# Six PSUM banks, counted anew in each block, for a recommendation tower's NOT, AND and OR products

### What is the reference?

```python
e = stack([tbl_f[ids[:, f]] for f in range(8)], axis=1)         # (2048, 8, 1024)
t = tanh(relu(e[:, [2, 3]] @ Wn1 + bn1) @ Wn2 + bn2)             # NOT, 1024 -> 1024 -> 1024
iv = e with fields 2 and 3 replaced by t
def pair_fuse(pairs, W1, b1, W2, b2):
    v = concatenate([iv[:, pairs[:, 0]], iv[:, pairs[:, 1]]], axis=-1)   # 2048 wide
    return relu(v @ W1 + b1) @ W2 + b2
and_out = pair_fuse([[0, 1], [2, 3]], Wa1, ba1, Wa2, ba2)
or_out = pair_fuse([[4, 5]], Wo1, bo1, Wo2, bo2)
z = (and_out.sum(1) + or_out.sum(1) + iv[:, fields in no pair].sum(1)) / count
h = concatenate([z, dense_ctx], axis=1)                          # 1040 wide
h = relu(h @ W_top1 + b_top1); h = relu(h @ W_top2 + b_top2)
y = h @ W_top3
```

### Which lines change?

`mm` has six PSUM banks instead of four. The products of NOT, AND and OR take bank n % 6, where n counts from 0 in each block (in OR's top products from 8 on), because the number of products of a block is no multiple of six. The waits follow: product n of a block waits, from n = 6 on, for product n - 6; products 1 to 5 wait for the whole block before, and product 0 for all but its last product. The folded products at the start keep four banks. OR has its own constants. ScalarE and VectorE read the banks under the new numbers.

```diff
--- before.py
+++ after.py
@@ -43,6 +43,7 @@
 
 
 RING = 4
+BANKS = 6
 G_FOLD = 2 * KT
 G_NOT = NOTS * 2 * KT
 G_AND = AND_PAIRS * KT + MT1
@@ -224,7 +225,7 @@
         sums = [wt_area[:, 2, :], wt_area[:, 3, :]]
         wt1ds, dens = side[0:D, 0, :], side[0:D, 1, :]
 
-        mm = ctx.enter_context(nc.psum_tensor("mm", [P, RING, BLOCK], fp32))
+        mm = ctx.enter_context(nc.psum_tensor("mm", [P, BANKS, BLOCK], fp32))
         tl = ctx.enter_context(nc.psum_tensor("tl", [P, 2, BLOCK], fp32))
 
 
@@ -640,6 +641,10 @@
                     last.then_inc(tl_full, 1)
 
 
+            def bank_free(i, per, first, n):
+
+                pe.wait_ge(act_freed, i * per + (first + (n - BANKS + 1 if n >= BANKS else min(n, 1) - 1)))
+
             def not_block(i):
                 for j in range(NOTS):
                     for t in range(RT):
@@ -647,9 +652,9 @@
                     if j == 0:
                         pe.wait_ge(lo_done, IN_N2)
                     for m in range(KT):
-                        g = G0_NOT + j * 2 * KT + m
-                        pe.wait_ge(act_freed, i * G_NOT + (g - RING + 1))
-                        products(mm[:, g % RING, :],
+                        n = j * 2 * KT + m
+                        bank_free(i, G_NOT, G0_NOT, n)
+                        products(mm[:, n % BANKS, :],
                                  [(lambda h, k=k: W_not[:, m, h, k * P:(k + 1) * P],
                                    lambda h, k=k: X[:, j, h, k, :]) for k in range(KT)]).then_inc(mm_full, 1)
                     if j == 0:
@@ -660,9 +665,9 @@
 
                     for bt in range(RT):
                         for nh in range(2):
-                            g = G0_NOT + j * 2 * KT + KT + 2 * bt + nh
-                            pe.wait_ge(act_freed, i * G_NOT + (g - RING + 1))
-                            products(mm[:, g % RING, :],
+                            n = j * 2 * KT + KT + 2 * bt + nh
+                            bank_free(i, G_NOT, G0_NOT, n)
+                            products(mm[:, n % BANKS, :],
                                      [(lambda h, k=k: Hb[:, h, k, bt * P:(bt + 1) * P],
                                        lambda h, k=k: W_not[:, KT + k, h, nh * HALF:(nh + 1) * HALF])
                                       for k in range(KT)],
@@ -705,18 +710,18 @@
                         for q in range(2):
                             pe.wait_ge(next_turned[q], i * uses(NEXT_LAST[q]) + 16)
                     for m in range(KT):
-                        g = G0_AND + pair * KT + m
+                        n = pair * KT + m
                         pe.wait_ge(slice_in[m], 16)
-                        pe.wait_ge(act_freed, i * G_AND + (g - RING + 1))
-                        pair_group(g % RING, m, 2 * pair, vectors_whole if pair and m == 0 else None).then_inc(mm_full, 1)
+                        bank_free(i, G_AND, G0_AND, n)
+                        pair_group(n % BANKS, m, 2 * pair, vectors_whole if pair and m == 0 else None).then_inc(mm_full, 1)
 
                 def sums_split(k):
                     pe.wait_ge(h_split, i * (2 * KT) + (SPLIT_NOT + KT + k + 1))
 
                 for m in range(MT1):
-                    g = G0_AND + AND_PAIRS * KT + m
-                    pe.wait_ge(act_freed, i * G_AND + (g - RING + 1))
-                    top_group(g % RING, m, Fs, Hb, None if m else sums_split).then_inc(mm_full, 1)
+                    n = AND_PAIRS * KT + m
+                    bank_free(i, G_AND, G0_AND, n)
+                    top_group(n % BANKS, m, Fs, Hb, None if m else sums_split).then_inc(mm_full, 1)
 
 
             for q in range(2):
@@ -727,12 +732,12 @@
 
                 for m in range(KT):
                     pe.wait_ge(slice_in[m], 32)
-                    if m < RING:
-                        pe.wait_ge(act_freed, G0_OR - RING + m + 1)
-                        pe.wait_ge(dve_freed, i * (2 * MT1) + (MT1 + m + 1))
+                    if m < BANKS:
+                        pe.wait_ge(act_freed, G0_OR - (m == 0))
+                        pe.wait_ge(dve_freed, i * (2 * MT1) + ((m + RING if m < RING else m - RING + 2) + 1))
                     else:
-                        pe.wait_ge(act_freed, i * KT + (G0_OR + m - RING + 1))
-                    pair_group(m % RING, m, 0).then_inc(mm_full, 1)
+                        pe.wait_ge(act_freed, i * KT + (G0_OR + m - BANKS + 1))
+                    pair_group(m % BANKS, m, 0).then_inc(mm_full, 1)
                 pe.wait_ge(rem_turned, i * 16 + 16)
                 pe.wait_ge(dense_in, i * 16 + 16)
                 pe.wait_ge(top_in, 32)
@@ -745,11 +750,11 @@
                         def or_split(k):
                             pe.wait_ge(h_split, i * KT + (SPLIT_AND + k + 1))
 
-                        if n < RING:
-                            pe.wait_ge(act_freed, i * KT + (G0_OR + KT - RING + n + 1))
+                        if n < BANKS:
+                            pe.wait_ge(act_freed, i * KT + (G0_OR + n + 3))
                         else:
-                            pe.wait_ge(dve_freed, i * (2 * MT1) + (2 * MT1 + n - RING + 1))
-                        top_group(n % RING, m, weights, x, or_split if n == 1 else None).then_inc(mm_full, 1)
+                            pe.wait_ge(dve_freed, i * (2 * MT1) + (2 * MT1 + n - BANKS + 1))
+                        top_group((KT + n) % BANKS, m, weights, x, or_split if n == 1 else None).then_inc(mm_full, 1)
                         if q:
                             pe.wait_ge(tl_freed, i * T_OR + max(m, 1))
                             pe.matmul(tl[:, m % 2, :], wt1ds[:, m * P:(m + 1) * P], dens,
@@ -862,7 +867,7 @@
 
                         act.wait_ge(h_split, i * (NOTS * KT) + max(j * KT + m, 1))
                         for dst in (Hb[:, 0, m, :], tmp[:, m % 2, :]):
-                            last_one = A(dst, mm[:, g % RING, :], ACT.Relu, bias=b_not[:, j, m:m + 1],
+                            last_one = A(dst, mm[:, (j * 2 * KT + m) % BANKS, :], ACT.Relu, bias=b_not[:, j, m:m + 1],
                                          scale=u[:, V_NOT1 + j:V_NOT1 + j + 1])
                         last_one.then_inc(act_freed, 1)
                         if m == 4:
@@ -881,7 +886,7 @@
                             n = 2 * bt + nh
                             g = G0_NOT + j * 2 * KT + KT + n
                             act.wait_ge(biased, i * (NOTS * KT) + (j * KT + n + 1))
-                            A(t_out[:, bt % 2, nh * HALF:(nh + 1) * HALF], mm[:, g % RING, :],
+                            A(t_out[:, bt % 2, nh * HALF:(nh + 1) * HALF], mm[:, (g - G0_NOT) % BANKS, :],
                               ACT.Tanh).then_inc(act_freed, 1)
                             if n == 0 and not final:
                                 take_next(RT - 1)
@@ -920,14 +925,14 @@
                         after(h_split, i * (2 * KT) + (SPLIT_NOT + pair * KT + m - 1))
                         dsts = ((Hb[:, 0, m, :],) if pair == 0 else ()) + (tmp[:, m % 2, :],)
                         for dst in dsts:
-                            last = A(dst, mm[:, g % RING, :], ACT.Relu, bias=b_pair[:, bass.ds(i, 1), m],
+                            last = A(dst, mm[:, (pair * KT + m) % BANKS, :], ACT.Relu, bias=b_pair[:, bass.ds(i, 1), m],
                                      scale=u_pair[:, bass.ds(i, 1), m])
                         last.then_inc(act_freed, 1)
                 act.wait_ge(and_out, i * 16 + 16)
                 for m in range(MT1):
                     g = G0_AND + AND_PAIRS * KT + m
                     after(mm_full, i * G_AND + (g + 1))
-                    A(acc[:, m, :], mm[:, g % RING, :], ACT.Copy,
+                    A(acc[:, m, :], mm[:, (AND_PAIRS * KT + m) % BANKS, :], ACT.Copy,
                       scale=top_pair[:, bass.ds(i + 1, 1)]).then_inc(act_freed, 1)
                 split_row(R_AND - 1)
                 act.wait_ge(act_freed, i * G_AND + (G0_AND + G_AND))
@@ -952,7 +957,7 @@
                         act.wait_ge(y_ready, i + 1)
                     after(h_split, i * KT + (SPLIT_AND + m - 1))
                     for dst in (Hb[:, 0, m, :], tmp[:, m % 2, :]):
-                        last = A(dst, mm[:, m % RING, :], ACT.Relu, bias=b_pair[:, bass.ds(i, 1), m],
+                        last = A(dst, mm[:, m % BANKS, :], ACT.Relu, bias=b_pair[:, bass.ds(i, 1), m],
                                  scale=u_pair[:, bass.ds(i, 1), m])
                     last.then_inc(act_freed, 1)
                     if m % 2:
@@ -1310,7 +1315,7 @@
                             n = 2 * bt + nh
                             g = G0_NOT + j * 2 * KT + KT + n
                             dve.wait_ge(mm_full, i * G_NOT + (g + 1))
-                            V.scalar_tensor_tensor(out=mm[:, g % RING, :], in0=mm[:, g % RING, :],
+                            V.scalar_tensor_tensor(out=mm[:, (g - G0_NOT) % BANKS, :], in0=mm[:, (g - G0_NOT) % BANKS, :],
```

(2 more changed lines are left out.)

### What does the profiler show before the change?

How to read it: one execution, slowest core, us unless ns; L and a number is a source line. 1 busy time by engine, 2 the same in 40 slices (tenths; PEclk the granted TensorE clock), 3 DMA queues, 4 the chain that set the end, 5 groups by cost and what they waited for, 6 DMA issues and landing times.

```text
span 2178.8 us, 26260 instructions
## 1 busy us (share of the span) xinstructions
PE 2100.4 (96%) x9264; PEld 942.3 (43%) x9264; DVE 1020.0 (47%) x1298; ACT 539.6 (25%) x637; POOL 616.2 (28%) x585
## 2 busy tenths in 40 slices
PE   7999999898999994999999999999999999999999
PEld 3454444343444441444444444444444444344443
DVE  8646746656566555456455545645641201212112
ACT  1653313223223131221132122122211111121111
POOL 0013323223232332543454254345421100101101
PEclk9989999999999997999999999999999999999999
DMA  8347697675875898764377467447854623515315
GB/s 330 103 159 222 196 249 209 196 212 184 269 205 185 272 248 227 208 136 117 108 149 154 81 145 164 87 125 162 234 196 122 125 69 64 119 39 106 97 34 91
DMA packets 413652, 348.46 MB, mean 160 GB/s; under 512 B 358856, under 2 KB 359112, under 8 KB 405532
## 3 DMA queue, kind: packets, MB, share of 16 engines
q1 hardware_dynamic: 332060, 168.74, 34.1%
q0 software_dynamic: 76032, 155.34, 24.2%
q10 hardware_dynamic: 5504, 23.63, 2.8%
HBM read 339.05 MB, written 50.42 MB: 179 GB/s over the span
## 4 chain that ended last, share of the span: by engine, by line
PE 65%; DMA 17%; DVE 9%; issue 6%; ACT 1%; POOL 0%; DVEq 0%; POOLq 0%; SPq 0%; ACTq 0%
PE mm L619 58%; DMA side<-in_table,stage 10%; DMA rows<-in_table,stage 5%; PE mm L629 5%; DVE piece L1109 3%; PE tl L761 1%; DVE part_max L1109 1%; DVE few L1109 1%; PE tl L755 1%; DMA Wt<-t_rows,stage 1%; DVE X L1272 1%; DMA X<-Wt 1%; DVE Hb L1225 1%; DMA X<-in_w2ta 0%; PE tl L766 0%
## 5 line engine op out<-in xcount | busy, mean ns | idle before, releaser
L619 PE MATMUL mm<-X,W 128*128 128x512 f16 x6144 | 1342.7, 382 | 48.6 <-DMA X<-Wt 29.4
L619 PEld LDWEIGHTS mm<-X,W 128*128 128x128 f16 x6144 | 603.0, 98 | 787.5 <-issue 49.4
L619 PE MATMUL mm<-W,Hb 128*128 128x512 f16 x1536 | 333.5, 380 | 5.5 <-ACT acc L884 4.3
L442 POOL DMA_INDIRECT rows<-in_table,stage x160 | 171.6, 1073 | 532.7 <-DVE X L1189 143.8
L1225 DVE TENSOR_TENSOR Hb<-tmp,Hb 128x512 f16<-128x512 f32 x128 | 88.3, 691 | 353.5 <-ACT tmp L955 312.3
L619 PEld LDWEIGHTS mm<-W,Hb 128*128 128x128 f16 x1536 | 149.9, 98 | 187.8 <-ACT acc L884 5.5
L442 POOL DMA_INDIRECT side<-in_table,stage x128 | 138.8, 1084 | 213.8 <-DVE piece L1109 183.2
L619 PE MATMUL mm<-Hb,Fw 128*128 128x512 f16 x768 | 169.2, 380 | 0.2 <-DVE Hb L1406 0.2
L1109 DVE TENSOR_REDUCE piece<-side 128x1 f32<-128x1024 f32 x56 | 68.2, 1218 | 163.4 <-DMA side<-in_table,stage 163.2
L884 ACT ACTIVATE acc<-mm 128x512 f32<-128x512 f32 x64 | 38.2, 597 | 387.4 <-DVE mm L1313 387.4
L1243 DVE SCALAR_TENSOR_TENSOR Wt<-side,few,Wt 128x1024 f32<-128x1024 f32 x80 | 102.8, 1285 | 45.6 <-DMA side<-in_table,stage 40.4
(11 more groups left out here) (182 smaller groups left out, 1355.7 us busy)
## 6 DMA issues: line engine op xcount, KB each, us to landing
X<-in_pair_w SPq DMA_DIRECT2D x16, 1024.0 KB, 9.7
pair_split<-X SPq DMA_DIRECT2D x16, 1024.0 KB
t_rows<-acc ACTq DMA_DIRECT2D x32, 512.0 KB
W<-pair_split SPq DMA_DIRECT2D x16, 1024.0 KB, 8.5
W<-in_wn SPq DMA_DIRECT2D x2, 4096.0 KB, 18.7
rem_split<-rows SPq DMA_DIRECT2D x12, 512.0 KB, 5.1
X<-in_w2ta SPq DMA_DIRECT2D x8, 512.0 KB, 10.8
X<-in_w2to SPq DMA_DIRECT2D x8, 512.0 KB, 3.3
```

What stands on the lines that cost most here:

```text
L442: return pool.indirect_dma_start(dst, None, source, bass.IndirectOffsetOnAxis(ap=index, axis=0), bounds_check=bound, oob_is_err=False)
L619: last = pe.matmul(bank, a(pa), b(pb), start=(n == 0), stop=(n == 3 * len(pairs) - 1))
```

### What were the times without the change?

| | before |
|---|---|
| median of 3 runs | 2179.25 us (2169.46 to 2183.45) |
| profiled execution | 2180.57 us, span 2178.8 us |
| TensorE busy | 2100.4 us (96%), mean granted clock 0.985 |
| VectorE, ScalarE, GpSimd busy | 1020.0, 539.6, 616.2 us |
| DMA | 348.46 MB, mean 160 GB/s |
| NOT stage, by TensorE's products | 132.8 to 832.8 us |
| AND stage | from 862.1 us |

### What did the forecast say?

The prediction took TensorE, 96% busy, as the bound. Block starts 31 us plus clock 3 us minus 10 us saved gave 24 us, less a little absorbed by AND's inputs: +23 us, 2202 us, range 2190 to 2213.

### What happened to the run time?

Slower: a run takes 3.2% more time than it did.

| | before | after |
|---|---|---|
| median of 4 runs each | 2179.43 us (2169.46 to 2183.45) | 2265.47 us (2233.52 to 2277.01) |
| ratio | | 1.0316, 95%: 1.0221 to 1.0412 |
| span of the profiled execution | 2178.8 us | 2275.2 us |
| TensorE busy | 2100.4 us | 2112.4 us |
| mean granted clock | 0.985 | 0.965 |

In that trace all of the loss lies in NOT: AND's first product starts 97.2 us later, and the span is 96.4 us longer. TensorE is busy 12.0 us longer with the same matmuls, at a lower mean clock; the rest is idle time.

What follows compares the result with a forecast made beforehand.

Steps and rivals of the forecast that it cites:

- nothing to gain or lose outside NOT: In AND and OR: TensorE waits nowhere for a bank and evictions follow products within about a microsecond, so nothing changes.
- what the block start costs by itself: At three block starts: product 0 waits for product 30, and each start loses two products, 10.4 us, 31 us in all.
- credit of 10 us for waits saved inside the block: Inside NOT's blocks: six banks give two more products of slack, saving 10 us of 11.7 us of waits, clock included.
- the prediction's 9.2 us: At the block starts of the kernel before: TensorE's waits for banks, 2.6 + 5.5 + 1.1 us of 20.9 us.
- the 3 us for the clock: At the two block starts that waited less before: longer idle lowers TensorE's clock, adding 3 us.
- The gathers do not speed up meanwhile: In NOT: the gathers VectorE works through, which pace the tanh activations that free banks, get no faster during the added wait.
- The way to no loss: At AND's start: inputs land at 862 us regardless, the 29.4 us wait swallows the whole delay, and time stays 2180 us.

### Why was the prediction wrong: the start wait was sized about right, and its effect on the transposes was left out?

**The main cause.** The new wait at the start of each NOT block makes the loss, not the number of banks. The changed kernel took 2246.9 us (the mean of its executions of 2260.18 and 2233.52 us; ratio 1.032, interval 1.022 to 1.041). With four banks and only that wait added the kernel took 2247.4 us (ratio 1.032); with six banks in an order that needs no such wait it took 2186.6 us (1.003, interval 0.999 to 1.007). The wait costs in two ways. TensorE idles at three block starts. And in the first field of a block ScalarE and VectorE used to be behind, and split tiles 1 and 2 of the next rows 2.9 us apart; now they run level with TensorE, and split them 5.2 us apart. In the first field of blocks 2 to 4 the three DMA transposes of these rows then take 40 to 44 us on the sync queue instead of 19 to 21, and the gathers behind them are late. With the transposes held back until all splits were done and then issued together, which gave the kernel before nothing (2186.2 us), the changed kernel took 2203.8 us. So the long bursts are worth about 2246.9 - 2203.8 = 43 us of the 67 us lost.

**Right: nothing to gain or lose outside NOT.** The prediction saw no bank waits in AND and OR and expected no change there. From AND's first product to the end took 1316.7 us before (2178.8 - 862.1) and 1315.9 us after (2275.2 - 959.3).

**Right in size: what the block start costs by itself.** It was forecast that product 0 of a block has to wait for product 30 of the one before, until 321.0 us at the first such start, that the starts lose 31 us in all and the clock 3 us, and that 23 us are left after a credit of 10 us for waits saved inside the blocks. The trace shows 321.9 us. With the long bursts taken out by the hold, the waits at the starts came to 40.5 us against 10.1 us in the kernel before (the prediction's 9.2 us left out two of 0.3 and 0.6 us), which is 30 us more. The other waits of TensorE inside NOT fell from 14.7 to 5.7 us, its wait ahead of AND grew from 29.4 to 32.5 us, and AND began 23 us later. Its busy time did not grow (2098.6 us, 2100.4 before), so the 3 us for the clock were not seen there; with the long bursts, in the changed kernel, they were 12.0 us. Against the kernel before with the same hold, AND began 17 us later and the whole kernel took 18 us longer.

**Wrong, and the step that failed: "The gathers do not speed up meanwhile", and nothing else about them changes.** The sum took the pace of the gathers and the transposes as given and moved TensorE alone against it. It read VectorE's lag as something that only sets when banks come free. The lag also set the spacing of the splits, and so the times at which transposes and gathers meet in the DMA engines. In one first field of the changed kernel the three transposes took 43.9 us instead of 18.9, VectorE waited 22.5 us for one gather (14.0 before), and TensorE then waited 6.3 us for its rows and 7.7 us in four waits for VectorE's low parts. The next block began 36.3 us late, after 14.5 us at the start before, so that block added 21.8 us. The three block starts and AND's start came 14.5, 36.3, 63.1 and 97.2 us late; the forecast had 10.4 us for each start, and 23 us in the end after the credit.

**Not borne out as a gain of six banks: the credit of 10 us for waits saved inside the block.** With six banks and no wait at the start, where this credit, counted on the 11.7 us of waits elsewhere (6.5 us of them between the two fields), should have been left alone, the kernel was not faster (1.003). The waits for a tanh came to 22.3 us instead of 20.9 us, in fewer places, and those for VectorE's low parts to 10.3 us in seven places instead of 1.2 us in two: TensorE met the same VectorE one layer later. In the changed kernel with the hold the waits inside the blocks did fall, by 9 us; but there TensorE also idles at the starts while VectorE catches up, and which of the two saved them was not separated.

**The way to no loss did not happen.** The wait ahead of AND did not swallow the delay; it grew from 29.4 to 55.2 us.

**What stays open.** Why a burst doubles is shown only as far as the experiments reach. Wherever the splits of tiles 1 and 2 lay 5.2 us apart and the transposes followed them, the burst was long, 33 to 44 us in six first fields of two kernels; holding the transposes together behind such splits brought it to 11 us. Delaying the transposes alone, with splits and gathers in their old rhythm, left the bursts at 17 to 22 us and the kernel at 2184.9 us. In a long burst it is the second and third transpose that are slow (19.7 and 16.3 us instead of 3.6 and 5.2). Which gather meets which transpose, and what they share, was not separated.

The last field before AND is open too. From the start of its second layer to AND's first product it took 102 us in the changed kernel's trace, which is 31 of the 97 us. It took 89 us with six banks and no wait at the start, and 74 us with six banks and the hold, but 68 to 73 us in the four traces with four banks. Six banks may thus have a cost of their own there; each figure is from one trace, and this was not tested.

### What carries over to other kernels?

When a ring of buffers is counted anew in each pass of a loop and the pass is no multiple of the ring, look at the seam: the slack there is what the numbering leaves (here the first product of a block waits for the last but one of the block before), however many buffers there are. Ordering the same six banks so that each was last used four or more products back removed the loss here. More buffers help only where the engine that frees them has time to catch up; here much of the same lag came back as another wait. And ask of an engine that runs behind what its lag times: once it runs level, its transfers start at other moments, and the same bytes may take twice as long, as three transposes did here (43.9 us instead of 18.9).

### What did the runs show of the hardware?

Three transposes of 128x2048 fp16 tiles from one queue took 10.9 to 43.9 us, depending on what ran beside them. With the splits of the four tiles 5.2, 2.9 and 3.7 us apart they took about 20 us, and 14 to 22 us when held until the splits were done. With the splits 5.9, 5.2 and 4.4 us apart they took 33 to 44 us, and 11 to 12 us when held. In a long burst the DMA share stood at 1.1 to 1.4, while the rate was 56 to 134 GB/s in six of seven windows of 5 us; in the short burst of the kernel before it was 292 to 400 GB/s at a share of 1.0 to 1.2, in four of five windows. So a full DMA share says little of the bytes moved.

The granted clock was 0.50, the lower of the two levels (1.2 GHz), in the window from 321 to 326 us, after TensorE had been idle for 14 us, and 1.00 (2.4 GHz) in the next 5 us.

The Trainium skill, "PSUM — Partial Sum Buffer", section "Specifications (TRN2)", gives 8 banks of 2 KiB for each partition. Six for the products and two for the tail's tile are thus all there are; no run here shows this limit.
